# Retention layer with an int8-style gate on eight cores: two x transposes moved one step earlier in a slot, and VectorE's side work laid out anew

### Which function is being tuned?

```python
x = L0_attn_x                        # (8, 2048, 1024) float32
xn = _layernorm(x, axis=-1)
# retention, 8 heads, KEY_DIM 128, HEAD_DIM 256
q, k, v, g = xn @ wq, xn @ wk * KEY_DIM ** -0.5, xn @ wv, xn @ wg
qr = q * cos + _rotate_every_two(q) * sin
kr = k * cos + _rotate_every_two(k) * sin
qk = einsum('bhik,bhjk->bhij', qr, kr) * mask      # decay mask, causal
qk = qk / clip(abs(qk.sum(-1, keepdims=True)), 1.0, None)
out = einsum('bhij,bhjd->bihd', qk, vr)
out = out * rsqrt(mean(out * out, axis=-1, keepdims=True) + 1e-5)
s = (silu(g) * out) @ wo
# gate: rows of xn and columns of rhs rounded to 127 levels, then a 1024x1024 product
lhs_scale = max(abs(xn), axis=-1) / 127 ; rhs_scale = max(abs(rhs), axis=0) / 127
f = (round(xn / lhs_scale) @ round(rhs / rhs_scale)) * lhs_scale * rhs_scale
return x + s * silu(f)
```

### What was edited?

The x transposes of slots 1 to 4 move from behind steps 2 and 3 to behind steps 1 and 2, on TensorE and on ScalarE. On VectorE the side work's maximum and the stats of the first x tile go between `floor` and `ztile` of the last tile of the unit before, and the rest of the side work becomes three pieces; the chain of small operations that makes the token scales (`row_scales`) goes from a slot's end into its middle, and GpSimd's first rstd of a slot goes ahead of a factor. Slot 0 is written out, in the order that it had.

```diff
-X_T = {0: (4, 5, 6, 7), 1: (8, 9), 2: (10, 11), 3: (12, 13), 4: (14, 15)}
+X_T = {1: (8, 9), 2: (10, 11), 3: (12, 13), 4: (14, 15)}
...
# GpSimd
             if u >= 2:
                 factor(4 * u - 5)
-            if u >= 1:
-                factor(4 * u - 4)
             if u in X_N:
                 rstd(X_N[u][0])
             if u >= 1:
+                factor(4 * u - 4)
                 factor(4 * u - 3)
...
# VectorE
             step(v.reduce_max(ram, side_tile(n), axis=AX.X, apply_absolute_value=True))
+
+        def side_scale(u):
+            n = rhs_block(u)
+            if n is None:
+                return
             v.wait_ge(s_v, nv[0])
             step(v.tensor_scalar(rsc[:, n:n + 1], ram, 1e-12, 1.0 / 127.0, ALU.max, ALU.mult))
             v.wait_ge(s_v, nv[0])
             step(v.reciprocal(ric[:, n:n + 1], rsc[:, n:n + 1]))
...
             step(v.tensor_scalar(xt, xt, ric[:, n:n + 1], None, ALU.mult))
+
+        def side_third(u):
+            n = rhs_block(u)
+            if u == X0 + NT:
+                row_scales()
+            if n is None:
+                return
+            xt = side_tile(n)
             dst = staging_free("r", n)
             v.wait_ge(s_v, nv[0])
             v.tensor_scalar(dst, xt, MAGIC, MAGIC, ALU.add, ALU.subtract).then_inc(s_side, 1)
...
             keys(a)
             if a >= 1:
                 floor(4 * a - 1)
+            side_first(u)
+            if xn:
+                stats(xn[0])
+            if a >= 1:
                 ztile(4 * a - 1)
             if u == NU:
                 quantise(2)
             mask(4 * a + 1)
-            side_first(u)
+            side_scale(u)
+            floor(4 * a)
             if u < NU:
                 rope_cos(u)
-            floor(4 * a)
-            if xn:
-                stats(xn[0])
             ...
             mask(4 * a + 2)
             ztile(4 * a)
-            floor(4 * a + 1)
             if xn:
                 normalise(xn[0])
+            floor(4 * a + 1)
+            side_second(u)
             mask(4 * a + 3)
             ztile(4 * a + 1)
-            side_second(u)
+            side_third(u)
             if len(xn) > 1:
                 stats(xn[1])
+            floor(4 * a + 2)
             if u < NU:
                 rope_sin(u)
             if u == NU:
                 ffn_drain(1)
-            floor(4 * a + 2)
             ztile(4 * a + 2)
...
# TensorE (ScalarE's order changes in the same way)
             fill(u, 2)
             tile_step(a, 1)
+            if u in X_T:
+                x_tile(X_T[u][0])
             fill(u, 3)
             tile_step(a, 2)
             if u in X_T:
-                x_tile(X_T[u][0])
+                x_tile(X_T[u][1])
             fill(u, 4)
             tile_step(a, 3)
-            if u in X_T:
-                x_tile(X_T[u][1])
             if u >= 2:
                 z_unit(u - 2)
```

More of the change, by code:

```diff
@@ L111, in transposes_in_order @@
 def transposes_in_order():
-    uses = [("x", i) for i in range(4)]
-    for u in range(NU):
-        if u >= 1:
-            uses.append(("k", u - 1))
-        uses += [("x", i) for i in X_T.get(u, ())[:2]]
+    uses = [("x", i) for i in range(8)]
+    for u in range(1, NU):
+        uses.append(("k", u - 1))
+        uses += [("x", i) for i in X_T.get(u, ())]
         if u >= 2:
             uses.append(("z", u - 2))
-        uses += [("x", i) for i in X_T.get(u, ())[2:]]
         if rhs_block(u - 1) is not None:
@@ L691, in vector @@
                 diagonals(1)
-            if u == X0 + NT:
-                row_scales()
             if u == NU - 2:
@@ L795, in scalar @@
                ).then_inc(s_cA, 1)
-        for u in range(NU):
+        half(0, 0)
+        half(0, 1)
+        value_gate(0, 0)
+        value_gate(0, 1)
+        x_tile(4)
+        value_gate(0, 2)
+        x_tile(5)
+        value_gate(0, 3)
+        x_tile(6)
+        x_tile(7)
+        for u in range(1, NU):
             a = u - 1
@@ L799, in scalar @@
             half(u, 1)
-            if a >= 0:
-                state(4 * a)
-                squares(4 * a)
+            state(4 * a)
+            squares(4 * a)
             value_gate(u, 0)
[L804 to L810, removed]
+            state(4 * a + 1)
+            squares(4 * a + 1)
             if u in X_T:
                 x_tile(X_T[u][0])
[L813 to L816, removed]
+            value_gate(u, 1)
+            state(4 * a + 2)
+            squares(4 * a + 2)
             if u in X_T:
                 x_tile(X_T[u][1])
+            value_gate(u, 2)
+            state(4 * a + 3)
+            squares(4 * a + 3)
             if u >= 2:
@@ L825, in scalar @@
             value_gate(u, 3)
-            if u == 0:
-                x_tile(6)
-                x_tile(7)
             n = rhs_block(u - 1)
@@ L986, in tile_step @@
         def tile_step(a, i):
[L988 to L992, removed]
+            outputs(a, i)
+            state(a, i)
+            if i < 3:
+                scores(a, i + 1)
         def scale_rows(g):
@@ L1020, in tensor @@
             x_tile(i)
-        for u in range(NU):
+        for k in range(4):
+            fill(0, k)
+        x_tile(4)
+        fill(0, 4)
+        x_tile(5)
+        fill(0, 5)
+        x_tile(6)
+        x_tile(7)
+        for u in range(1, NU):
             a = u - 1
             fill(u, 0)
-            if a >= 0:
-                scores(a, 0)
-                keys(a)
+            scores(a, 0)
+            keys(a)
             fill(u, 1)
```

### What did one profiled run look like?

The page is one execution under the profiler, slowest core; times in us unless marked ns, Lnnn a source line. Parts: engine busy times, 40 slices in busy tenths (PEclk is TensorE's granted clock), DMA queues, the critical chain, the costliest instruction groups (busy, mean ns, idle before and its releaser), DMA issues.

```text
span 643.6 us, 12570 instructions; the slowest of 8 cores (637.4 to 643.6 us)
## 1 busy us (share of the span) xinstructions
PE 597.1 (93%) x3453; PEld 311.3 (48%) x3520; DVE 356.0 (55%) x773; ACT 298.4 (46%) x806; POOL 169.5 (26%) x349
## 2 busy tenths in 40 slices
PE   1878888999999999999999999989889999999997
PEld 1444444444555555555555555545444444444443
DVE  6566664655666666666666666645543434343421
ACT  2545655555666655565555566555541212121210
POOL 2233331132222222322222222322212121313133
PEclk9989999999999999999999999999989999999999
DMA  8974311153452343533443353466711323232212
GB/s 243 327 135 140 136 51 50 49 115 84 99 122 77 82 90 79 130 83 83 103 112 84 83 130 84 118 92 117 183 21 49 116 83 114 82 116 81 82 50 81
DMA packets 24433, 66.83 MB, mean 104 GB/s; under 512 B 3120, under 2 KB 3376, under 8 KB 23984
## 3 DMA queue, kind: packets, MB, share of 16 engines
q1 hardware_dynamic: 19088, 50.80, 24.8%
q0 software_dynamic: 5136, 15.21, 14.5%
q10 hardware_dynamic: 144, 0.03, 0.0%
HBM read 64.45 MB, written 8.39 MB: 113 GB/s over the span
## 4 chain that ended last, share of the span: by engine, by line
PE 79%; DMA 7%; issue 4%; DVE 4%; ACT 2%; POOL 1%; SPq 1%; POOLq 0%; DVEq 0%; ACTq 0%
PE psP L918 28%; PE psO L1088 17%; PE psP L915 14%; PE psP L1009 8%; PE psT L873 5%; DMA zt_r<-x_tm 4%; DMA sw_r<-qk_r 2%; PE psO L962 2%; PE psO L958 2%; PE psS L983 2%; PE psC L933 1%; POOL ep L389 1%; DMA wt_r<-wvg 1%; ACT xn_r L723 1%; DVE sm L548 1%
## 5 line engine op out<-in xcount | busy, mean ns | idle before, releaser
L918 PE MATMUL psP<-wt_r,xn_r 128*128 128x512 bf16 x990 | 238.0, 381 | 3.5 <-DMA wt_r<-wvg 1.5
L918 PEld LDWEIGHTS psP<-wt_r,xn_r 128*128 128x128 bf16 x1024 | 95.1, 98 | 94.9 <-issue 3.0
L915 PE MATMUL psP<-xn_r,wt_r 128*128 128x512 bf16 x496 | 122.5, 386 | 3.6 <-ACT xn_r L723 2.9
L510 DVE SCALAR_TENSOR_TENSOR zs<-psO,ep,gs 128x256 bf16<-128x256 f32 x128 | 61.9, 484 | 115.5 <-POOL ep L389 115.1
L1088 PE MATMUL psO<-xn_r,zt_r 128*128 128x512 bf16 x499 | 113.1, 380 | 0.7
L387 POOL TENSOR_TENSOR ep<-ep 128x1 f32<-128x1 f32 x128 | 24.0, 188 | 285.6 <-DVE ep L501 285.6
L756 ACT CAST vt<-psP 128x256 bf16<-128x256 f32 x128 | 47.6, 372 | 98.9 <-PE psP L918 92.9
L1088 PEld LDWEIGHTS psO<-xn_r,zt_r 128*128 128x128 bf16 x512 | 49.7, 98 | 57.9 <-issue 1.0
L389 POOL TENSOR_TENSOR ep<-ep,sm 128x1 f32<-128x1 f32 x128 | 72.3, 565 | 18.4 <-POOL ep L387 0.2
L915 PEld LDWEIGHTS psP<-xn_r,wt_r 128*128 128x128 bf16 x512 | 49.0, 99 | 55.9 <-issue 7.0
L441 POOL TENSOR_TENSOR wt_r<-sw_r,wt_r 128x512 f32<-128x512 f32 x32 | 40.4, 1264 | 126.2 <-DVE sw_r L710 126.2
(11 more groups left out here) (70 smaller groups left out, 655.0 us busy)
## 6 DMA issues: line engine op xcount, KB each, us to landing
zt_r<-x_tm SPq DMA_DIRECT2D x16, 512.0 KB, 6.7
sw_r<-qk_r SPq DMA_DIRECT2D x64, 128.0 KB, 2.6
xs<-x_tm SPq DMA_DIRECT2D x16, 512.0 KB, 3.6
wt_r<-x_tm SPq DMA_DIRECT2D x16, 512.0 KB, 3.7
out<-wt_r SPq DMA_DIRECT2D x32, 256.0 KB, 2.0
wt_r<-wvg POOLq DMA_DIRECT2D x14, 512.0 KB, 5.5
xs<-rhsT SPq DMA_DIRECT2D x8, 512.0 KB, 3.5
xn_r<-wo POOLq DMA_DIRECT2D x4, 1024.0 KB, 11.0
```

The costliest lines, as they stand in the source:

```text
L510: v.scalar_tensor_tensor(zs[:, 1024 * p + 256 * i:1024 * p + 256 * i + 256], ps_o[out_bank(t)][:, 0:256], fcl[:, t % 8:t % 8 + 1], gs[:, 1 ...
L915: ins = t.matmul(b[:, 0:512], wqk[h % 2][:, c, 128 * k:128 * k + 128], xnT[:, tg, c, :], start=(c == 0), stop=(c == NC - 1))
L918: ins = t.matmul(b[:, 0:512], xnT[:, tg, c, 128 * (k - 2):128 * (k - 2) + 128], wvg[h % 2][:, c, :], start=(c == 0), stop=(c == NC - 1))
```

### How fast was the old version?

| | |
|---|---|
| measured, lowest / median / highest of 3 | 646.29 / 735.49 / 752.97 us |
| profiled execution's own time | 645.31 us |
| span of its slowest core | 643.6 us (eight cores 637.4 to 643.6) |
| TensorE busy | 597.1 us, 93% |
| VectorE, ScalarE, GpSimd busy | 356.0, 298.4, 169.5 us |
| mean granted TensorE clock | 0.991 to 0.996 by core |

### What was predicted before the run?

TensorE was taken to bound the kernel, busy for 597 of 643.6 us. Terms of 5 + 3 - 1 = 7 us, all on its path, brought 646.3 us to about 639.5 us, with a range of 635 to 647 us.

### Faster or slower?

Faster: a run takes 2.7% less time than it did.

The changed kernel takes 628.8 us (single runs 628.3 to 629.4) where the kernel before takes 646.3 us in the same comparison: ratio 0.9729, 95% interval 0.9706 to 0.9753. That is 17.5 us or 2.7% faster, where 7 us was forecast. Each kernel also has slow executions, which are left out of the ratio: 735.5 and 753.0 us before, and 667.8 us after, where the cores of one die had a mean granted clock of 0.92 to 0.96 and those of the other 0.99 to 1.00.

A forecast was written before the change was run, and what follows sets the result against it.

The forecast's parts named there:

- the two mechanisms that were named: Slots 2 to 4: z transposes no longer wait for ScalarE's copies, 5 us; slots 5 to 7: earlier gatings, about 3 us.
- its first: Whole kernel: TensorE has hardly a gap from slot 9 until the last, so only waits in slots 1 to 8 can return.
- The back-to-back transposes in slots 2 to 4: On psT, z waits about 1.7 us for ScalarE's copy; a fill and step between transposes should remove three waits, 5 us.
- The normalising just in time: Tile 15 is wanted about 2.5 us sooner, near 94.7 us; normalising should just make it, losing up to 0.3 us per slot.
- The side work's maximum in slots 5 to 7: The 1.21 us maximum moves into VectorE's wait between floor and gating, bringing the first gating forward: about 3 us back.
- The weights that would come later: Head 2's weights, already 1.5 us late in slot 8, would be waited for about 1 us longer because slots get shorter.
- The last slot left out: End of the kernel: gains were expected only from TensorE's waits in slots 1 to 8, so the sum held nothing here.
- Slot 30, also left out: No gain was counted here; token scales in mid-slot touch one slot with three output banks and should cost nothing.

### Why was the prediction wrong in size?

The forecast was 639.5 us (635 to 647), a gain of 7 us, all of it in slots 2 to 8; the kernel took 628.8 us, a gain of 17.5 us. The direction and the two mechanisms that were named were right. The main cause of the measured gain is that in slots 2 to 8 TensorE no longer waits for ScalarE's copies ahead of the z transposes (three waits of 1.7 us) or for gatings (three of 1.1 us), and waits 0.2 instead of 1.5 us for weights: 11.9 us of the 16.2 us by which the eight cores' spans shrank as a mean lie there (106.10 to 94.15 us). Another 4.7 us lie in slot 30 and in the last slot, partly offset by 0.5 us at the start. On the slowest core of each kernel it is 11.6 us in slots 2 to 8 and 7.6 us in slot 30 and the last slot, less 2.5 us at the start.

The step of the prediction that failed is its first, that a new order can only give back what TensorE waits for in slots 1 to 8. It put slot 30 and the last slot at nothing, and they gave 4.7 us. TensorE's waits there, 2.4, 2.1 and 1.2 us, stood in the trace of the kernel before. The moved lines of VectorE run in every slot, and so they act wherever a slot is short of slack. The terms of the sum for slots 2 to 8 were also too small, 7 us for a measured 11.9: 5 for 6.4 us, 3 for 4.2 us, and a loss of 1 us for a gain of 1.3 us.

- **The back-to-back transposes in slots 2 to 4: right, and sized too small.** The forecast gave 5 us for three waits of 1.7 us of the z transpose behind ScalarE's copy. These slots became 6.4 us shorter. With the transposes alone put back they grew by 5.9 us (kernel 634.3 us), so the mechanism is shown, and a wait of 1.7 us costs 1.8 to 2.1 us.
- **The normalising just in time: right for the whole change.** The forecast named up to 0.3 us per slot for being late and left it out of its sum. With the transposes moved and VectorE left in the old order the kernel took 642.0 us, slots 2 to 4 gained only 4.4 us, and TensorE waited 0.5 to 1.0 us in each of slots 1 to 4 for a normalised tile. With VectorE's new order these waits go: in slot 4 the tile is ready at 92.49 us for a transpose at 92.86. VectorE's new order alone, with the old transposes, gains 0.5 us in these slots; so 1.5 of the 6.4 us come only with both together.
- **The side work's maximum in slots 5 to 7: the mechanism right, the size a quarter too small.** The forecast took the named wait, 1.1 us per slot, 3 us in all. Slots 5 to 7 became 1.3 to 1.5 us shorter each, 4.2 us together, since a wait of 1.1 us costs a slot some 0.3 us more than its length. With the maximum alone put back, the waits for the gating came back in slots 5, 6, 7 and also 8; slots 5 to 7 grew by 3.4 us and slot 8 by 0.8 us, and the kernel took 632.0 us.
- **The weights that would come later: wrong in sign.** The forecast took 1 us off, because shorter slots leave a load less time. But the load's issue stands on GpSimd behind the factor of the slot's third tile, and the change moved that tile's floor ahead of the rotation's sine half. On the slowest cores the issue came 12.95 us after the key transpose of slot 7 before, and 9.69 us after; the wait fell from 1.5 to 0.2 us. With that floor alone put back the wait was 0.7 to 2.3 us by core, and slot 8 went from 13.41 to 14.87 us.
- **The last slot left out: 2.7 us.** The forecast said that only slots 1 to 8 had anything to give back. One moved line brings most of the gain here: the floor of the third tile ahead of the second drain, so that GpSimd's 1.13 us pass while VectorE drains, and TensorE waits 1.08 instead of 2.44 us for the fourth quantised tile. With that line alone put back the stretch behind slot 31 grew from 181.86 to 184.57 us, against 184.54 before the change. Part of these means is TensorE's clock, which fell there on three of eight cores before, on five with the line put back and on none after the change; on cores without a fall the stretch took 183.4 to 184.8, 183.3 to 183.6 and 181.6 to 182.2 us.
- **Slot 30, also left out: 2.0 us as a mean, 4.0 us on the slowest core.** The forecast held the chain of the token scales to be free, since its slot has three output banks. That looked at the gating, but the chain, behind a swap for which VectorE waited 1.7 to 3.4 us and behind the late floor of the third tile, delayed the next slot's mask, by 1.3 to 1.6 us on four cores. Neither the chain nor the floor put back alone brings this back (slot 30 at 12.66 and 12.69 us, against 12.57); both together bring 13.36 us. The other 1.2 of the 14.56 us before go with a longer wait for the swap (2.43 against 1.62 us as a mean) and with the clock, which fell on two cores; why the swap landed later there stays open.

The low clock made the waits dearer than their length. In slot 30 of the kernel before, eight matmuls that take 1.89 us took 3.19 us behind the late mask on core 2 (granted clock 0.69 from 432 to 436 us), and the slot took 16.58 us; core 5 had the same late mask, 1.55 us, kept a granted clock of 1.00, and its slot took 14.94 us. So the fall cost 1.6 us there. The Trainium skill, "TensorE: Matmul & The Clock Gate", Part 1, gives for back-to-back matmuls of 512 columns a distance from start to start of 426.7 ns at 1.2 GHz and of 215.7 ns at 2.4 GHz. The trace agrees: after the change sixteen of them take 3.62 us and eight take 1.89 us, which is 0.216 us for each of the eight more, and six matmuls at twice that distance make up the difference of 1.30 us.

### What carries over to other kernels?

Before pricing a new order, list the bottleneck engine's waits for every stretch in which the moved lines run, the first and last turns of the loop too, and follow each to the instruction order that makes it. Do it on the slowest core and on one that is not slow: here slot 30 took 13.5 us on four cores and 16.6 us on the one that set the time. Where a small step goes to another engine and back, as floor, GpSimd's factor and gating do here with 1.14 us of waiting between them, put the floor as early as its input allows and independent work into the gap; the same early floor also releases whatever stands behind the other engine's step, such as a load's issue. Undo the parts singly and in pairs: here two of them each cost 0.1 us in their slot and together 0.8 us.

### What did the runs show of the hardware that was not expected?

- A wait of TensorE of 1.1 us lengthened a slot by 1.3 to 1.5 us. Two parts of the rest can be read off. The wait is counted from the end of the matmuls ahead, while outputs that need not wait start 0.16 us before that end (118.16 us, where the matmuls that start at 116.43 us take 1.89 us). And the instructions behind the wait start with small gaps: outputs at 124.77, 124.90, 125.03 us where undisturbed ones follow at 0.11 us.
- After waits of the same length TensorE's clock fell on some cores and not on others of the same execution: behind a mask that came 1.50 and 1.37 us late it fell to 0.50 on cores 2 and 0, behind one 1.55 and 1.27 us late it stayed at 1.00 on cores 5 and 6.
- The swap of the rotation, two transfers of 128 KB whose median from issue to landing is 2.6 us, took so long beside a load of wo (1024 KB, median 11.0 us) that VectorE waited 3.2 us for it in slot 29, and 3.8 us in slot 30 on a core of the kernel with the floor put back. The slot behind such a wait was the longer, the longer the wait, as long as the floor stood behind it; with the floor ahead of it, waits of up to 2.2 us cost at most 0.3 us.
